# Peer retrieval run over 16 token tiles in one program instead of batch by batch, with the lists in four parts

## The diff under test

The four blocks become one program over 16 tiles, with no barrier inside. In the step of tile t the kernel retrieves for tile t, forms the down products of tile t + 1, makes the list of tile t + 2 and the similarities of tile t + 3. The list is cut in four parts, one behind the weighing of each round. Tiles that were copied between batches (`xT_old`, `turned_old`) are now double buffers, and the norm of the next batch is made in the rounds of an earlier tile. The product of the query weights with the keys moves into the same program. `ACT_ROUNDS` is empty, so the branches on it are not taken. The three steps ahead of tile 0 only fill the pipeline.

```diff
--- before.py
+++ after.py
...
-        w_parts = sb("w_parts", [P, PARTS, QT, NK], BF16)
-        w_rest = sb("w_rest", [P, QT, NK])
-        xT = sb("xT", [P, KC, T])
-        xT_old = sb("xT_old", [P, KC, T])
-        turned = sb("turned", [P, ROWS, QT, NK])
-        turned_old = sb("turned_old", [P, 2, QT, NK])
-        sims = sb("sims", [P, QT, PH, 2, NK])
+        w_parts = sb("w_parts", [P, 2, PARTS, NK], BF16)
+        w_rest = sb("w_rest", [P, NK])
+        xn = sb("xn", [P, QT, D])
+        square = sb("square", [P, D])
+        xT = sb("xT", [P, 2, KC, T])
+        turned = sb("turned", [P, 2, ROWS, NK])
+        sims = sb("sims", [P, 2, PH, 2, NK])
...
+        LEAD = 3
+
+        def tiles():
+
+            for t in range(-LEAD, NT):
+                yield t, t >= 0, t + 1 if 0 <= t + 1 < NT else None, t + 2 if 0 <= t + 2 < NT else None, \
+                    t + 3 if t + 3 < NT else None
+
+        def begins(t):
+
+            return t + LEAD if t + LEAD < NT and (t + LEAD) % QT == 0 else None
+
...
+                def outer(r):
+
+                    if r % RN in ACT_ROUNDS:
+                        pe.wait_ge(sem("hot_part_act"), act_rounds(r))
+                    else:
+                        pe.wait_ge(sem("hot_part_dve"), dve_rounds(r))
+                    pe.wait_ge(sem("hot_w_ready"), r + 1)
+                    if r >= 2:
+                        pe.wait_ge(sem("weighted"), 2 * (r - 1))
...
+                def up_products(t):
+                    pe.wait_ge(sem("weighted"), 2 * RN * (t + 1))
+                    if t >= 1:
+                        pe.wait_ge(sem("x_added"), t)
+                    pe.wait_ge(sem("sims_stored"), 2 * min(t + LEAD + 1, NT))
+                    for i in range(ET):
+                        last = pe.matmul(ps[:, 1, 0:D], act_h[:, t % 2, i, :], up[:, i, :],
+                                         start=(i == 0), stop=(i == ET - 1))
+                    last.then_inc(sem("up_ready"), 1)
+
...
+                def similarities(t):
+                    pe.wait_ge(sem("xT_ready"), KC * (t // QT + 1))
+                    if t >= LEAD:
+                        pe.wait_ge(sem("turned_stored"), 2 * (t - LEAD + 2) if t - LEAD + 1 < NT else 2 * NT)
+                    elif t:
+                        pe.wait_ge(sem("sims_stored"), 2 * t)
+                        pe.wait_ge(sem("turned_stored"), 2 * max(t - 1, 0))
+                    if t > LEAD:
+                        pe.wait_ge(sem("x_added"), t - LEAD)
+                    for a in range(2):
+                        for c in range(KC):
+                            last = pe.matmul(ps[:, a, :], xT[:, (t // QT) % 2, c, (t % QT) * P:(t % QT + 1) * P],
+                                             w_sim[:, c, a * BANK:(a + 1) * BANK],
+                                             start=(c == 0), stop=(c == KC - 1))
+                        last.then_inc(sem("sims_ready"), 1)
+
+                def turn_lists(t):
+                    pe.wait_ge(sem("lists_ready"), t + 1)
+                    pe.wait_ge(sem("sims_stored"), 2 * min(t + 2, NT) - 1)
+                    for i in range(ROWS):
+                        last = pe.transpose(ps[:, 0, i * P:(i + 1) * P],
+                                            twice[:, i, :, :].rearrange("p a s -> p (a s)"), core.ident[:, :])
+                    last.then_inc(sem("lists_turned"), 1)
+
...
+                for t, live, t1, t2, t3 in tiles():
+                    for n in range(RN):
+                        if live:
+                            outer(t * RN + n)
+                        if n == 0 and t1 is not None:
+                            turn_lists(t1)
+                        if n in (1, 2) and begins(t) is not None:
+                            turn_x(begins(t), n - 1)
+                        if n == 3 and t3 is not None:
+                            similarities(t3)
+                        if t1 is not None:
+                            down_products(t1, range(n * STEPS, (n + 1) * STEPS))
+                    if live:
+                        up_products(t)
 
...
+                for t, live, t1, t2, t3 in tiles():
+                    for n in range(RN):
+                        if n == 0 and t1 is not None:
+                            store_turned(t1)
+                        if n in (1, 2) and begins(t) is not None:
+                            copy_xT(begins(t), n - 1)
+                        if live and n + 1 in ACT_ROUNDS:
+                            part_one_hot(t * RN + n + 1)
+                        if n == 3 and t3 is not None:
+                            store_sims(t3)
+                        if t1 is not None:
+                            gelu(t1, range(n * STEPS, (n + 1) * STEPS))
+
...
+                def tile_weights(r):
+
+                    t, c = divmod(r, RN)
+                    pool.wait_ge(sem("parts_ready"), t + 1)
+                    pool.wait_ge(sem("hot_tile_ready"), r + 1)
+                    if r >= 2:
+                        pool.wait_ge(sem("outer_ready"), r - 1)
+                    for part in range(PARTS):
+                        last = pool.tensor_tensor(
+                            hot_w[:, r % 2, part, :, :], hot_tile[:, r % 2, :, :],
+                            w_parts[:, t % 2, part, c * CG:(c + 1) * CG].unsqueeze(2)
+                            .broadcast_to([P, CG, ET]), ALU.mult)
+                    last.then_inc(sem("hot_w_ready"), 1)
+
+                def split_weights(t):
+
+                    pool.wait_ge(sem("turned_stored"), 2 * (t + 1))
+                    if t >= 2:
+                        pool.wait_ge(sem("hot_w_ready"), RN * (t - 1))
+                    parts = w_parts[:, t % 2, :, :]
+                    chain(pool.tensor_copy(parts[:, 0, :], turned[:, t % 2, 2, :]))
+                    chain(pool.tensor_tensor(w_rest[:, :], turned[:, t % 2, 2, :], parts[:, 0, :], ALU.subtract))
+                    chain(pool.tensor_copy(parts[:, 1, :], w_rest[:, :]))
+                    pool.tensor_tensor(parts[:, 2, :], w_rest[:, :], parts[:, 1, :], ALU.subtract)\
+                        .then_inc(sem("parts_ready"), 1)
+
...
+                for t, live, t1, t2, t3 in tiles():
+                    for n in range(RN):
+                        if live:
+                            tile_weights(t * RN + n)
+                        if n == 1 and t1 is not None:
+                            split_weights(t1)
+                        if begins(t + 1) is not None and t >= 0:
+                            if n == 0:
+                                root(rstd, "var_ready", "rstd_ready", (t + 1 + LEAD) // QT)
+                            if n == 1:
+                                root(ssq, "ssq_ready", "rms_ready", (t + 1 + LEAD) // QT)
+
...
+                def largest(t):
+                    dve.wait_ge(sem("sims_stored"), 2 * (t + 1))
+                    for h in range(PH):
+                        for a in range(2):
+                            last = dve.max(s8[:, h, a, :], sims[:, t % 2, h, a, :])
+                    chain(last)
+                    for h in range(PH):
+                        for a in range(2):
+                            last = dve.max_index(i8[:, h, a, :], s8[:, h, a, :], sims[:, t % 2, h, a, :])
+                    last.then_inc(sem("sims_used"), 1)
+                    dve.wait_ge(sem("sims_used"), t + 1)
+
+                def largest_sums(t):
+                    dve.tensor_copy(i8f[:, :, :, :], i8[:, :, :, :])
+                    chain(dve.tensor_tensor(
+                        sums[:, :, :].rearrange("p h (a b) -> p h a b", a=PK),
+                        s8[:, :, 0, :].unsqueeze(3).broadcast_to([P, PH, PK, PK]),
+                        s8[:, :, 1, :].unsqueeze(2).broadcast_to([P, PH, PK, PK]), ALU.add))
+                    for h in range(PH):
+                        last = dve.max(f8[:, h, :], sums[:, h, :])
+                    chain(last)
+                    for h in range(PH):
+                        last = dve.max_index(pk[:, h, :], f8[:, h, :], sums[:, h, :])
+                    chain(last)
...
+                def find_keys(t):
+                    for a in range(2):
+
+                        chain(dve.tensor_tensor(pick,
+                                                abf[:, a, :].unsqueeze(2).broadcast_to([P, NSLOT, PK]),
+                                                iota[:, 0:PK].unsqueeze(1).broadcast_to([P, NSLOT, PK]),
+                                                ALU.is_equal))
...
+                    if t:
+                        dve.wait_ge(sem("lists_turned"), t)
+                    dve.tensor_copy(twice[:, :, :, :],
+                                    lists[:, :, :].unsqueeze(2).broadcast_to([P, ROWS, 2, NSLOT]))\
+                        .then_inc(sem("lists_ready"), 1)
+
+                def one_hot(r):
+                    t, n = divmod(r, RN)
+                    cols = slice(n * CG, (n + 1) * CG)
```

(219 more changed lines are left out.)

266 lines of the change are left out of this document (55 added, 211 removed).

## The program it belongs to

```python
def _L1_ffn_ref(x, w_q, keys, expert_down, expert_up, norm_w):   # H = 8, DK = 128, K = 8, NKEYS = 64
    xn = _rmsnorm(x, norm_w)                                     # x comes layer-normed
    q = (xn @ w_q.T).reshape(b, t, H, 2, DK)
    sim1 = jnp.einsum('bthd,hkd->bthk', q[..., 0, :], keys[:, :, 0, :])
    sim2 = jnp.einsum('bthd,hkd->bthk', q[..., 1, :], keys[:, :, 1, :])
    s1, i1 = jax.lax.top_k(sim1, K)
    s2, i2 = jax.lax.top_k(sim2, K)
    all_idx = (i1[..., :, None] * NKEYS + i2[..., None, :]).reshape(b, t, H, K * K)
    all_sc = (s1[..., :, None] + s2[..., None, :]).reshape(b, t, H, K * K)
    fs, pk = jax.lax.top_k(all_sc, K)
    fi = jnp.take_along_axis(all_idx, pk, axis=-1)
    hidden = jax.nn.gelu(jnp.einsum('btd,bthkd->bthk', xn, expert_down[fi]), approximate=False)
    hidden = hidden * jax.nn.relu(fs)
    return jnp.einsum('bthk,bthkd->btd', hidden, expert_up[fi])
x = x + _L1_ffn_ref(_layernorm(x), ...)
```

## Where the time went without the edit

| | |
|---|---|
| time, median of 3 runs | 3109.64 us (3105.54 to 3119.89) |
| profiled execution | 3115.9 us, span 3114.1 us |
| TensorE (PE) busy | 2478.7 us, 80% of the span |
| VectorE (DVE) busy | 1779.8 us, 57% |
| GpSimd (POOL) busy | 1163.7 us, 37% |
| ScalarE (ACT) busy | 942.3 us, 30% |
| mean granted TensorE clock | 0.907 of full speed |

### Its profile

One profiled execution on the slowest core, in us unless ns is written; L12 is line 12 of the kernel. 1 busy time (PEld: TensorE's weight loads), 2 busy tenths in 40 slices (PEclk: granted clock), 3 DMA queues, 4 the chain that ended last, 5 costly groups with the idle time before them and its releaser, 6 DMA issues. The chain is left out here.

```text
span 3114.1 us, 54954 instructions
## 1 busy us (share of the span) xinstructions
PE 2478.7 (80%) x21854; PEld 1922.4 (62%) x21854; DVE 1779.8 (57%) x4141; ACT 942.3 (30%) x1781; POOL 1163.7 (37%) x827
## 2 busy tenths in 40 slices
PE   4798888858882679897478889599973978979796
PEld 2566666646662667786435556366652877868696
DVE  2668686744535824432246766323228796968854
ACT  2665647303431022221135545222211202111010
POOL 0678787950000045443252330000001544544453
PEclk9999999989995899998779999799976989989898
DMA  2000101021001079999731110512000000000000
GB/s 95 23 28 28 42 14 55 1 72 43 1 2 41 1 267 326 310 332 230 236 98 36 52 42 2 196 45 78 7 1 1 2 2 2 2 2 2 2 2 29
DMA packets 100601, 214.14 MB, mean 69 GB/s; under 512 B 14708, under 2 KB 55928, under 8 KB 97912
## 3 DMA queue, kind: packets, MB, share of 16 engines
q1 hardware_dynamic: 78776, 151.95, 14.0%
q0 software_dynamic: 16528, 53.17, 6.1%
q10 hardware_dynamic: 5040, 5.47, 0.5%
HBM read 181.01 MB, written 29.53 MB: 68 GB/s over the span
## 5 line engine op out<-in xcount | busy, mean ns | idle before, releaser
L2607 POOL TENSOR_TENSOR pr_hot_w<-pr_hot_tile,pr_w_parts 128x512 bf16<-128x512 bf16 x192 | 324.5, 1715 | 259.8 <-DVE pr_hot_tile L2690 259.8
L541 DVE TENSOR_TENSOR_SCAN ssm_h<-ssm_dA,ps 128x1024 f32<-128x1024 f32 x128 | 290.8, 2279 | 143.0 <-PE ps L247 122.2
L516 POOL TENSOR_TENSOR ssm_h<-ssm_h,ssm_c_all 128x1024 f32<-128x1024 f32 x128 | 309.8, 2420 | 155.0 <-DVE ssm_h L541 154.8
L2154 POOL DMA_INDIRECT moe_xg<-x_rows_scratch,moe_token_row x192 | 187.6, 977 | 324.6 <-PE ps L2170 187.1
L247 PEld LDWEIGHTS ps<-ssm_diag_b,ssm_uT 128*128 128x128 f32 x2048 | 252.4, 195 | 57.2 <-issue 44.0
L2478 PE MATMUL ps<-pr_xT_old,pr_down 128*128 128x128 f32 x2048 | 251.3, 284 | 26.8 <-issue 17.3
L2478 PEld LDWEIGHTS ps<-pr_xT_old,pr_down 128*128 128x128 f32 x2048 | 244.5, 199 | 34.6 <-issue 33.6
L247 PE MATMUL ps<-ssm_diag_b,ssm_uT 128*128 128x128 f32 x2048 | 255.5, 279 | 9.7 <-DVE ssm_h L541 9.7
L2186 PE MATMUL ps<-moe_xgT,moe_weights 128*128 128x128 f32 x1536 | 200.2, 286 | 61.5 <-DMA moe_weights<-L_ffn_experts_dram 53.5
L2505 PE MATMUL ps<-pr_up,pr_act_h 128*128 128x256 f32 x1024 | 233.5, 390 | 9.4 <-DVE pr_act_h L2705 9.4
L2186 PEld LDWEIGHTS ps<-moe_xgT,moe_weights 128*128 128x128 f32 x1536 | 187.0, 199 | 73.0 <-issue 43.5
(11 more groups left out here) (335 smaller groups left out, 4426.8 us busy)
## 6 DMA issues: line engine op xcount, KB each, us to landing
moe_weights<-L_ffn_experts_dram SPq DMA_DIRECT2D x192, 384.0 KB, 5.9
y_rows_scratch<-moe_y SPq DMA_DIRECT2D x96, 256.0 KB, 6.3
ssm_c_all<-xdbl_scratch SPq DMA_DIRECT2D x16, 1024.0 KB, 4.7
ga_cT<-ctx_T_dram SPq DMA_DIRECT2D x4, 1601.0 KB, 6.4
ca_cT<-ctx_T_dram SPq DMA_DIRECT2D x4, 1601.0 KB
ca_cN<-ctx_dram SPq DMA_DIRECT2D x4, 1536.0 KB
sa_flipped<-rel_rows_scratch SPq DMA_DIRECT2D x1, 4096.0 KB, 17.0
pr_down<-L_ffn_down_T_dram POOLq DMA_DIRECT2D x1, 4096.0 KB, 24.0
```

Source lines behind the costliest of these rows:

```text
L516: pool.tensor_tensor(hs, hs, c_all[:, HS * part:HS * (part + 1), :], ALU.mult)\
L541: dve.tensor_tensor_scan(h[:, s % RING, :, :].rearrange("p s t -> p (s t)"), dA[:, s % RING, :, :].rearrange("p s t -> p (s t)"), ps[:, HS ...
L2154: pool.indirect_dma_start(xg[:, i % RX, :], None, x_rows[:, :], bass.IndirectOffsetOnAxis(ap=token_row[:, i:i + 1], axis=0))\
L2607: last = pool.tensor_tensor(hot_w[:, r % 2, part, :, :], hot_tile[:, r % 2, :, :], w_parts[:, part, q, c * CG:(c + 1) * CG].unsqueeze(2) . ...
```

## Expected

VectorE and TensorE taking turns bound the peer stage: 66 us more from first to last one-hot, first one-hot 57 earlier, about +10 (3119 us); 7 more for clock and collisions; 3127 us taken, range 3104 to 3172.

## Measured

New time over old: 1.0201, so slower.

The changed kernel took 3175.28 us (median of 4 runs, 3165.20 to 3181.33) against 3109.36 us before: 1.0201 of the time before (95% interval 1.0172 to 1.0230), about 66 us slower. That is slower clear of noise; whether by more than two per cent, the interval leaves open. The forecast was 3127 us, slower; the median lies 3 us above its range (3104 to 3172), and the forecast rise of 18 us is little more than a quarter of the measured 66. The profiled execution took 3175.47 us, 59.6 us of span more than the profiled one before.

What follows compares the result with a forecast made beforehand.

Steps and rivals of the forecast that it cites:

- the ring of fourth weighing, sum, outer product and first weighing: Peer stage: the expert sum (14.05 us) waits for the fourth weighing, the next tile's first weighing for sum and outer product.
- 32.3 us from first to fourth weighing: VectorE per tile, first weighing to end of fourth: weighings 4 x 2.3, one-hots 3 x 2.9, list parts 14, plus 0.4.
- idle for some 10 us after it: VectorE's idle time within the forecast 47.7 us a tile of the peer stage.
- TensorE's own work in that stretch: TensorE from a tile's first weighing to the end of its fourth: 32 us, below VectorE's 32.3.
- the earlier start of the first one-hot: Two lists ahead of it instead of four and no barrier: about 2349 instead of 2406 us, 57 earlier.
- A tile without a list: One tile in the path from first to last one-hot, put at 34 us.
- three tiles, in whose rounds the norm of the next batch is made: Three norms inside the path from first to last one-hot, about 7 us each.
- the ordinary tile: Each of 14 tiles with lists: VectorE's 32.3 us, sum 14.1, outer product 1.3, making 47.7 us; 668 in all.
- The lowered clock of TensorE: TensorE pauses twice a tile for nearly 5 us, which may lower its clock; shares the 7 us allowance.
- the forecast's sum of 3119 us before its allowance: Whole kernel if the sum holds and nothing is lost to the clock: about +10 us; not slower, within the bound.
- the way from the first one-hot to the first weighing: Start of the path from first to last one-hot, put at 7.5 us.
- The 7 us allowed for clock and collisions: Half a microsecond a tile for TensorE's lowered clock and list work meeting GpSimd's products, 7 us more.

## Looking back

### Why the prediction was right in direction and short in size

**The main cause of the loss.** The list of VectorE work was moved out of the stretch in which VectorE has nothing else to do. Per tile the expert sum (14.0 us of TensorE) waits for the fourth weighing of VectorE, and the next weighing waits for that sum and one outer product. Before, the whole list stood behind the fourth weighing and ran beside the sum: the second and third tile of a batch, with a list, took 37.0 to 37.3 us, and tiles without one 34.3 to 34.6. After, three of its four parts stand ahead of the fourth weighing and are added to the sum. An ordinary tile took 49.0 us after the change; with only the list put back whole behind the fourth weighing it took 38.2 us, and the kernel 3019.7 us instead of 3175.3. The split alone, put into the kernel before with its batches and barriers, took 3226.8 us, 115 us more than the kernel before. Either way the four-part list is the loss: in the single program the split costs 156 us, and all the rest of the change is a gain of 92 us (0.9707 of the time before, 0.9673 to 0.9741), which leaves the loss of 66.

**What the prediction had right.** It read the ring of fourth weighing, sum, outer product and first weighing from the 12.17 us in which VectorE was idle before, and said that VectorE would need 32.3 us from first to fourth weighing and idle for some 10 us after it. Measured: 33.1 us, and 11.0 to 12.6. It set TensorE's own work in that stretch at 32 us, nearly as much; in one such tile TensorE was busy for 25.0 of the 33.1 us, so VectorE was the longer side by far. It put the earlier start of the first one-hot at 57 us; from the stage's own start it was 55.9. A tile without a list was put at 34 us and took 34.6.

**Where the sum was short: the norm.** It had three tiles, in whose rounds the norm of the next batch is made, at 7 us over an ordinary one, as plain VectorE work. They took 14.7 us over it, 44 us in place of 21. About 7 us was right for VectorE's own work (6.7 us more busy time where the waits were gone). The prediction had counted VectorE's operations and not GpSimd's order: there each of the norm's two square roots stands in front of the next round's weight products and waits for an input that VectorE makes late in the round, and so VectorE then waits 4.50 us for the outer product, twice a tile. With the roots one round later on GpSimd those waits were gone, the three tiles came down by 7.9 to 8.8 us each, and the kernel took 3146.3 us. That step of the prediction failed.

**Where the sum was short: the ordinary tile.** 47.7 us were forecast and 49.04 measured, in 14 tiles 19 us (the three with a norm counted at this base). VectorE's stretch from first to fourth weighing was 0.8 us longer than forecast: two list operations on it met GpSimd's products and took 0.88 instead of 0.23 us and 1.35 instead of 0.69. The sum then began 0.05 to 1.0 us after the fourth weighing, 0.4 on average, as TensorE came late from its own work: the mean granted clock of these tiles was 0.89 to 0.93 (1.00 is 2.4 GHz), with two pauses in the tile, 4.88 and 3.18 us in one of them. And in one of the eleven tiles the sum itself took 15.77 us at a granted clock of 0.89, instead of 13.98 at 1.00. The prediction named both causes, but allowed half a microsecond a tile for them in place of 1.3. Another 5.0 us of the profiled executions' difference comes from stages that the change does not touch.

**What was not the cause.** The lowered clock of TensorE, named in the prediction as what might be lost, cost little: TensorE was busy 41.4 us in one ordinary tile, at a mean granted clock of 0.90, against 38.0 at 1.00 with the list put back, but most of those 3.4 us fell into pauses: the start of the sum shows at most 1.0 us of it, and the sum itself was slower in one of the eleven ordinary tiles. No run raised the clock alone, so this is read from the trace. The collisions of VectorE and GpSimd are not the cause either: with the list put back VectorE was busy 36.55 us a tile against 37.15, and the tile was 11.3 us shorter. Neither was the single program: in it the split cost 156 us (3175.3 against 3019.7 us), in the batches 115.

**Why it came out above the range.** The terms that add are the norm tiles (23 us over the forecast), the ordinary tiles (19), and the 5 us ahead of the stage, on the forecast's sum of 3119 us before its allowance: 3166. About 3 us more are in small terms, such as the way from the first one-hot to the first weighing, 9.2 us instead of 7.5. The last 6 us are no term of the change: the profiled execution before took 3115.9 us, and the forecast added to the median, 3109. The 7 us allowed for clock and collisions covered somewhat over a third of the second term and none of the first.

### What to carry to other kernels

When two engines wait for each other in a ring, work that fills an engine's idle part of the ring costs little where it stands (here 2.4 to 2.7 us a tile for the whole list, in the kernel before), and nearly all of its time once it is spread evenly over the busy part (here 14.4 us for three of its four parts, forecast at 14); look for the wait that ends the idle time before moving work that seems to come in one block. An operation on a third engine that waits for a late input holds everything queued behind it, so place it behind work whose inputs come earlier. A change of several parts can hide a gain: here everything but the list's split was worth 92 us together, and the split took more than that back.

### What the runs showed of the hardware that was not expected

GpSimd's weight products slow down beside VectorE's one-hots, and not the other way round only. In the changed kernel each is 128x512 and takes 1.04 us at the median, up to 2.98 us where a one-hot of 2.28 us runs:

```profile
L2644 POOL TENSOR_TENSOR pr_hot_w<-pr_hot_tile,pr_w_parts x192: 1032/1038/2977, 2355.9 to 3142.7; 128x512 bf16<-128x512 bf16 x192
```

One such set of three, on VectorE and GpSimd:

```profile
2706.14 2.28 DVE L2750 TENSOR_TENSOR pr_hot_part<-pr_iota,pr_turned 128x2048 bf16<-128x2048 f32 x1
2706.36 4.97 POOL L2644 TENSOR_TENSOR pr_hot_w<-pr_hot_tile,pr_w_parts 128x512 bf16<-128x512 bf16 x3 [4.97 <-issue]
```

The first of the three begins 0.22 us after the one-hot and ends 0.90 us after it, and the other two take 1.04 us each, 4.97 us for the three. In turn a VectorE cast that takes 0.23 us alone took 0.88 us, and a comparison of 0.69 us took 1.35, where a product was running. The weighing, with one input from PSUM, took 2.3 us with and without a product beside it. The Trainium skill, page "SBUF — State Buffer", section "Who interferes with whom", has the two engines share a pair of ports as an exclusive lock that whoever issues first holds for its whole instruction, where VectorE is in a two-port mode, or has two SBUF inputs while the GpSimd operation reads SBUF. The trace agrees for the operations with two SBUF inputs: the one-hot holds the product back until it ends, and the product holds back the comparison. The cast has one input; it was held back as well, and that it ran in a two-port mode is not shown by a row here. The weighing, with only one of its two inputs in SBUF, was not held back.
